# DLRM tower on one core: fewer warming products at the head, and another order of TensorE's work in tiles 1 to 3

## The chip, the cores and the metric
One core of a Trainium2 chip (trn2). The metric is the device time of one execution in microseconds (us); less is better.

## The reference
A batch of 512 samples has a dense vector of 128 numbers and 26 ids, one for each of 26 embedding tables of 1,000 to 125,000 rows by 128, all float32:

```python
e = stack([tbl_f[ids[:, f]] for f in range(26)], axis=1)      # 512 x 26 x 128
combined = concatenate([dense[:, None, :], e], axis=1)         # 512 x 27 x 128
interactions = einsum('bfd,bgd->bfg', combined, combined)      # a 27 x 27 gram matrix a sample
flat = interactions[:, iu, ju]                                 # upper triangle, 351 numbers
h = concatenate([dense, flat, dense], axis=1)                  # 607
h = maximum(h @ W_top1 + b_top1, 0)                            # 512
h = maximum(h @ W_top2 + b_top2, 0)                            # 256
y = h @ W_top3                                                 # 1
```

## The kernel before, in words
The batch is four tiles (0 to 3) of 128 samples. `cols` holds, for each tile and sample, the 27 vectors as columns; everything before it fills `cols`, everything behind it works tile by tile. Each engine runs its own list of instructions in the order written; semaphores tie the lists together.

**Head.** POOL builds an identity matrix. TensorE (PE) then multiplies it with itself, for nothing but activity: `warm_narrow(WARM_FIRST)`, 14 products of 28 columns (L415); one product that broadcasts the ids of table 0 over the partitions (L418); `warm_narrow(WARM_NARROW - WARM_FIRST)`, 21 more narrow ones (L419); `keep_warm(WARM)`, 4 wide products of 128 columns (L420). The trace records two instructions for each float32 product, so these are x28, x42 and x8.

**Resident lookups.** The nine smallest tables (1,000 rows) are loaded whole by SP's DMA queue and looked up on TensorE with one-hot matrices: for each, 24 products of 512 columns (`look_up`, L301) run over 3 bfloat16 parts of the table (its upper half, `rest`, `low`) times 8 chunks. DVE makes the eight one-hot matrices (L657), then `rest` (L669) and `low` (L674). For table 0 these two are made in two halves. A product waits for its table and one-hot chunk, and the first of a part for that part. The last three tables' lookups are cut into two halves by tile (`look_up_half`, L314), and the second halves stand between early gram matrices.

**Gathered lookups.** For the 17 other tables POOL issues 68 indirect DMAs (L257), tile by tile. They are turned on TensorE in groups (t, k) of four tables, (t, 4) of one: `transposes(t, k)` (L276) waits for its gather and for its PSUM bank, and is copied to `cols` by ACT (bank 0) or DVE (bank 1), `copy_group` (L507).

**Tiles.** For tile t: `gram_part` (L331), 64 small products in each of an early and a late part; DVE turns the gram matrices (`turn_gram`, L630) and copies the halves (`halve_gram`, L637); `turn_pairs` (L342) turns them on TensorE, ACT copies (`copy_pairs`, L541); layer 1 is `layer1_dense` (4 products) and `layer1_pairs` (12 products), both L362; its relu is ACT's (L529), for tiles 2 and 3 half of it DVE's (`relu_h1_upper`, L615); `layer2` is 8 products (L392), its relu L536; `layer3` is 2 products (L401), and DVE copies the result out (`copy_y`, L625). `layer1_dense(t)` waits for the relu of tile t-1, which frees the same PSUM. TensorE's order over the tiles is written out by hand, L433 to L500, and so are ACT's (L563 on) and DVE's (L696 on). The last tile's gram matrices are turned by DVE in two parts (L642) and halved in three (L649); `keep_warm(KEEP)` and `keep_warm(KEEP_MORE)` (L487, L489) run on TensorE meanwhile.

Of the kernel before, what the change touches and what calls it, by code (L numbers as in the profile page):

```python
# [41 lines left out]
Q = 32  # L42
# [4 lines left out]
BANKS = 2  # L47
PARTS = 3
LATE = 3
WARM = 4  # L50
WARM_NARROW = 35
WARM_FIRST = 14
KEEP = 6
KEEP_MORE = 2
BANK = 512
TABLES = 4
# [6 lines left out]
def dlrm_tower(nc, dense, ids, small_ids, small, tables, w1_dense, w1_pairs, w2, vectors, out):  # L63
# [4 lines left out]
    C1, C2 = N1 // P, N2 // P  # L68
    G = COLS
# [10 lines left out]
    with ExitStack() as ctx:  # L80
# [182 lines left out]
        def _(pe):  # L263
# [6 lines left out]
            def transposes(t, k):  # L270
                b = bank(t, k)
                pe.wait_ge(gathered[t][k], 16 * len(GROUPS[k]))
                if uses(t, k, b) > 0:
                    pe.wait_ge(group_copied[b], uses(t, k, b))
                for n, f in enumerate(GROUPS[k]):
                    last = pe.transpose(turned[:, b, n, :], rows[:, t, f - RESIDENT - 1, :], identity[:])  # L276
                last.then_inc(group_turned[b], 1)
# [48 lines left out]
            def gram_part(t, qs):  # L326

                for q in qs:
                    for k in range(QUADS):
                        one = cols[:, t, Q * k + q, :]  # L330
                        last = pe.matmul(gram_rows[Q * k:Q * (k + 1), q, 0:G], one, one[:, 0:G], start=True, stop=True)  # L331
                if qs.stop == Q:
                    last.then_inc(gram_done, 1)

            def turn_pairs(t):

                pe.wait_ge(gram_halved, t + 1)
                if t > 0:
                    pe.wait_ge(pairs_copied, t)
                    pe.wait_ge(h2_relued[1], t)  # L340
                for c in range(CHUNKS):
                    last = pe.transpose(pairs_ps[:, c * P:(c + 1) * P],  # L342
                                        halves[:, c * FIRST:(c + 1) * FIRST, :].rearrange("b a s -> b (a s)"), identity[:])
                last.then_inc(pairs_turned, 1)
# [29 lines left out]
            def layer1_pairs(t):  # L374
                pe.wait_ge(w1p_landed, 16)
                pe.wait_ge(pairs_copied, t + 1)
                for n in range(C1):
                    for c in range(CHUNKS):
                        last = layer1(n, w1p[:, c, :], pairs[:, t % 2, c, :], stop=(c == CHUNKS - 1))
                    if n % 2 == 1:  # L380
                        last.then_inc(h1_done[n // 2], 1)
# [22 lines left out]
            def keep_warm(count):  # L404

                for _ in range(count):
                    pe.matmul(turned[:, 1, 0, :], identity[:], identity[:], start=True, stop=True)  # L407

            def warm_narrow(count):

                for _ in range(count):
                    pe.matmul(turned[0:Q, 1, 0, 0:G], identity[:, 0:Q], identity[:, 0:G], start=True, stop=True)  # L412

            pe.wait_ge(identity_ready, 1)
            warm_narrow(WARM_FIRST)  # L415
# [1 line left out]
            pe.wait_ge(first16_ready, 1)  # L417
            pe.matmul(spread_ps, ones16[:], ids_first16[:], start=True, stop=True).then_inc(ids_spread, 1)  # L418
            warm_narrow(WARM_NARROW - WARM_FIRST)  # L419
            keep_warm(WARM)  # L420
            for j in range(RESIDENT):
                if j == 1:
                    transpose_dense()
# [24 lines left out]
            gram_part(1, early)  # L448
            pe.wait_ge(found_copied, RESIDENT + LATE)
            turn_pairs(0)  # L450
            transposes(2, 1)
            layer1_pairs(0)
            transposes(2, 2)
            gram_part(1, late)
            transposes(2, 3)
            layer2(0, range(C2), range(C1))
            transposes(2, 4)
            layer1_dense(1)


            pe.wait_ge(cols_zeroed, 1)
            wait_for_tile(2)
            gram_part(2, early)
            turn_pairs(1)
            layer3(0)
            transposes(3, 0)
            layer1_pairs(1)
            transposes(3, 1)
# [5 lines left out]
            transposes(3, 2)  # L474
            layer1_pairs(2)
            transposes(3, 3)
            transposes(3, 4)
            layer2(2, [0], range(C1))


            wait_for_tile(LAST)
            gram_part(LAST, early)
            layer2(2, [1], range(C1))
            layer1_dense(LAST)
            layer3(2)
            gram_part(LAST, late)
            keep_warm(KEEP)  # L487
            turn_last_pairs(0)
            keep_warm(KEEP_MORE)  # L489
# [20 lines left out]
        @block.scalar  # L510
        def _(act):
            def copy_dense():

                act.wait_ge(group_turned[0], 1)
                act.copy(dense_t[:], turned[:, 0, :, :])
                act.copy(cols[:, :, :, RESIDENT], turned[:, 0, :, :]).then_inc(group_copied[0], 1)

            def copy_groups(groups):
                for t, k in groups:
                    if bank(t, k) == 0:  # L520
                        copy_group(act, act.copy, t, k)

            def relu_h1(t, banks):

                act.wait_ge(vec_landed, 16)
                for b in banks:
                    act.wait_ge(h1_done[b], t + 1)
                    for n in (2 * b, 2 * b + 1):
                        last = act.activation(h1[:, n, :], h1_ps[n], ACT.Relu, bias=b1[:, n:n + 1])  # L529
                    last.then_inc(h1_relued[b], 1)  # L530

            def relu_h2(t, ms):

                for m in ms:
                    act.wait_ge(h2_done[m], t + 1)
                    act.activation(h2[:, m, :], h2_ps[m], ACT.Relu, bias=b2[:, m:m + 1]).then_inc(h2_relued[m], 1)  # L536

            def copy_pairs(t):

                act.wait_ge(pairs_turned, t + 1)  # L540
                act.copy(pairs[:, t % 2].rearrange("a c b -> a (c b)"), pairs_ps).then_inc(pairs_copied, 1)  # L541

            def convert_ids(j):
                act.wait_ge(wide_landed[j], 16)
                if j >= 2:
                    act.wait_ge(onehot_ready, VC * (j - 1))
                act.copy(ids16[:, j % 2, :], ids_wide[:, j % 2, :]).then_inc(ids16_ready, 1)

            def copy_found(j):

                act.wait_ge(found, j + 1)
                act.copy(cols[:, :, :, j].rearrange("d t b -> d (t b)"), found_ps[j % 2]).then_inc(found_copied, 1)  # L552

            def copy_found_half(j, h):

                act.wait_ge(found, found_count(j, h))
                act.copy(cols[:, 2 * h:2 * (h + 1), :, j].rearrange("d t b -> d (t b)"),  # L557
                         found_half_ps[h][j - FULL]).then_inc(found_copied, 1)

            act.dma_start(ids_first[:], small_ids[0:1, :]).then_inc(wide_landed[0], 16)  # L560
            act.wait_ge(ids_spread, 1)
            act.copy(ids16[:, 0, :], spread_ps).then_inc(ids16_ready, 1)  # L562
            convert_ids(1)  # L563
            for j in range(RESIDENT):
                if j == 1:
                    copy_dense()
                for t, k in beside_lookup(j):
                    copy_group(act, act.copy, t, k)
                if j + 2 < RESIDENT:
                    convert_ids(j + 2)  # L570
                if j < FULL:
                    copy_found(j)
                else:
                    copy_found_half(j, 0)
                if j == FULL + 1:
                    copy_found_half(FULL, 1)
            both = range(2)
            copy_groups([(1, 3), (1, 4)])
            copy_found_half(FULL + 1, 1)
            copy_found_half(FULL + 2, 1)  # L580
            copy_pairs(0)
            copy_groups([(2, 0), (2, 1)])
            relu_h1(0, both)
            copy_groups([(2, 2), (2, 3)])
            relu_h2(0, both)
            copy_groups([(2, 4)])
            copy_pairs(1)
            copy_groups([(3, 0)])
            relu_h1(1, both)
            copy_groups([(3, 1)])  # L590
            relu_h2(1, both)
            copy_pairs(2)
            copy_groups([(3, 2)])
            relu_h1(2, [0])
            copy_groups([(3, 3), (3, 4)])
            relu_h2(2, both)
            for c in range(CHUNKS):
                act.wait_ge(pairs_turned, TILES + c)
                act.copy(pairs[:, LAST % 2, c, :], last_pairs_ps[c]).then_inc(pairs_copied, 1)
            relu_h1(LAST, [0])  # L600
            relu_h2(LAST, [0])

        @block.vector
        def _(dve):
# [91 lines left out]
            copy_groups([(1, 3), (1, 4)])  # L696
            turn_gram(0)
            halve_gram(0)
            copy_groups([(2, 0), (2, 1), (2, 2)])
            turn_gram(1)  # L700
            copy_groups([(2, 3), (2, 4)])
            halve_gram(1)
            copy_y(0)
            copy_groups([(3, 0), (3, 1)])
# [2 lines left out]
            copy_y(1)  # L707
            relu_h1_upper(2)
            copy_groups([(3, 2), (3, 3), (3, 4)])
            copy_y(2)  # L710
            turn_last_gram(0, FIRST + SHIFTS)
            halve_last_gram(0)
            turn_last_gram(FIRST + SHIFTS, G)
            for c in range(1, CHUNKS):
                halve_last_gram(c)
            relu_h1_upper(LAST)
            relu_h2_upper(LAST)
            copy_y(LAST)
# [51 lines left out]
```

## Time and profile before

| | us |
|---|---|
| median of 3 runs | 110.89 |
| lowest, highest | 109.34, 111.20 |
| the profiled execution's own time | 110.7 |
| its span in the trace | 108.7 |

The span goes from the first to the last recorded instruction; 2.0 us of the profiled execution lie around it. Times in the rows are us from the span's start. "x24" counts instructions; a float32 product counts two.

### The profile page before, as it was taken

What the parts mean: (1) busy time and instruction counts of PE and PEld (TensorE: products, weight loads), DVE (VectorE), ACT (ScalarE), POOL (GpSimd) and SP (SyncE); (2) the same over time, 40 slices, a digit from 0 to 9 for tenths busy, and PEclk for the clock granted to TensorE, in tenths of its full rate; (3) what the DMA queues carried; (4) which work ended last, traced back from release to release, by engine and by line L of the source; (5) the groups of instructions that cost most, each with busy time, mean ns of one, the idle gap of its engine ahead of it and who ended that gap; (6) DMA issues with size and microseconds to landing.
All of it is one profiled execution on the core that took longest, in us unless ns stands there. A gap on an engine that the chain in (4) does not pass through costs nothing.

```text
span 108.7 us, 3869 instructions
## 1 busy us (share of the span) xinstructions
PE 103.4 (95%) x1699; PEld 79.0 (73%) x1699; DVE 66.5 (61%) x126; ACT 37.3 (34%) x63; POOL 65.9 (61%) x75
## 2 busy tenths in 40 slices
PE   4999999999999999999999998999999999898992
PEld 4894544545454548989888896979798989897980
DVE  5599999999999999997110650058013813118122
ACT  4220282808080807724402023415162253110330
POOL 2777777677777777777776777777777730000000
PEclk9999999999999999999999999999999999999999
DMA  2889999999999899951121222212122210000000
GB/s 43 238 255 276 216 249 240 221 240 232 233 238 225 224 288 282 261 188 50 48 53 50 54 62 65 53 50 54 54 63 65 50 48 6 6 0 6 0 0 1
DMA packets 5594, 13.55 MB, mean 125 GB/s; under 512 B 1829, under 2 KB 1829, under 8 KB 5578
## 3 DMA queue, kind: packets, MB, share of 16 engines
q1 hardware_dynamic: 3400, 8.85, 33.1%
q0 software_dynamic: 2176, 4.46, 16.4%
q8 instruction: 13, 0.21, 0.9%
q14 instruction: 3, 0.02, 0.1%
q10 hardware_dynamic: 2, 0.00, 0.0%
HBM read 13.31 MB, written 0.00 MB: 122 GB/s over the span
## 4 chain that ended last, share of the span: by engine, by line
PE 91%; DVE 3%; issue 2%; ACT 1%; POOL 0%; POOLq 0%; DVEq 0%
PE gram L301 29%; PE layer_ps L362 14%; PE gram L331 12%; PE layer_ps L314 10%; PE layer_ps L392 6%; PE turned L276 6%; PE gram L314 5%; PE turned L412 4%; PE turned L407 2%; PE layer_ps L401 2%; DVE grams L642 1%; PE layer_ps L342 1%; DVE cols L507 1%; DVE h L615 1%; ACT cols L557 1%
## 5 line engine op out<-in xcount | busy, mean ns | idle before, releaser
L257 POOL DMA_INDIRECT rows<-table,ids_sb x68 | 65.1, 957 | 21.6 <-issue 20.4
L657 DVE TENSOR_SCALAR onehot<-ids,row_number 125x512 bf16<-125x512 f16 x72 | 23.5, 394 | 1.3 <-ACT ids L562 1.3
L507 ACT COPY cols<-turned 128x512 f32<-128x512 f32 (+1 forms) x14 | 13.0, 947 | 4.7 <-PE turned L276 4.7
L331 PE MATMUL gram<-cols 128*32 128x28 f32 x1024 | 13.3, 196 | 1.1 <-DVE cols L507 0.3
L331 PEld LDWEIGHTS gram<-cols 128*32 128x32 f32 x1024 | 11.2, 109 | 3.5 <-issue 2.3
L507 DVE COPY cols<-turned 128x512 f32<-128x512 f32 (+1 forms) x6 | 5.7, 945 | 13.1 <-PE turned L276 13.1
L362 PE MATMUL layer_ps<-pairs,w1p 126*128 126x128 f32 x96 | 11.8, 277 | 0.2 <-ACT pairs L541 0.2
L552 ACT COPY cols<-gram 128x512 f32<-128x512 f32 x6 | 6.5, 1083 | 15.6 <-PE gram L301 15.6
L362 PEld LDWEIGHTS layer_ps<-pairs,w1p 126*128 126x128 f32 x96 | 11.2, 192 | 0.5 <-issue 0.4
L301 PE MATMUL gram<-onehot,table 125*128 125x512 bf16 x48 | 11.4, 381 | 0.0
L669 DVE TENSOR_TENSOR rest<-table 125x1024 f32<-125x1024 f32 (+1 forms) x10 | 11.4, 1150 | 0.0
L301 PE MATMUL gram<-onehot,rest 125*128 125x512 bf16 x48 | 11.3, 379 | 0.0
L301 PE MATMUL gram<-onehot,low 125*128 125x512 bf16 x48 | 11.3, 379 | 0.0
L674 DVE TENSOR_TENSOR low<-rest 125x1024 bf16<-125x1024 f32 (+1 forms) x10 | 11.1, 1115 | 0.3
L276 PE MATMUL turned<-identity,rows 128*128 128x128 f32 x68 | 10.4, 274 | 0.0
L630 DVE STREAM_TRANSPOSE grams<-gram 128x896 f32<-128x896 f32 x3 | 5.5, 1841 | 7.6 <-PE gram L331 7.6
L276 PEld LDWEIGHTS turned<-identity,rows 128*128 128x128 f32 x68 | 8.0, 140 | 1.5 <-issue 0.5
L301 PEld LDWEIGHTS gram<-onehot,low 125*128 125x128 bf16 x48 | 4.7, 98 | 5.7
L301 PEld LDWEIGHTS gram<-onehot,rest 125*128 125x128 bf16 x48 | 4.7, 98 | 5.7
L392 PE MATMUL layer_ps<-h,w2s 128*128 128x128 f32 x64 | 8.3, 280 | 0.1
L301 PEld LDWEIGHTS gram<-onehot,table 125*128 125x128 bf16 x48 | 4.8, 100 | 4.4 <-issue 0.2
L392 PEld LDWEIGHTS layer_ps<-h,w2s 128*128 128x128 f32 x64 | 7.6, 191 | 0.3 <-issue 0.2
(62 smaller groups left out, 99.1 us busy)
## 6 DMA issues: line engine op xcount, KB each, us to landing
table<-table SPq DMA_DIRECT2D x9, 448.0 KB
ids_wide<-small_ids SPq DMA_DIRECT2D x8, 256.0 KB, 7.8
rows<-table,ids_sb POOLq DMA_INDIRECT x68, 7.0
w1p<-w_pairs SPq DMA_DIRECT2D x1, 756.0 KB
w1d<-w_dense SPq DMA_DIRECT2D x1, 512.0 KB, 6.5
w2s<-w SPq DMA_DIRECT2D x1, 512.0 KB, 10.3
table<-table SPq DMA_DIRECT2D x9, 52.0 KB
dense_sb<-dense SPq DMA_DIRECT2D x1, 256.0 KB, 7.0
```

Of the source, the lines that this page charges most:

```text
L257: pool.indirect_dma_start(rows[:, t, n, :], None, tables[n], bass.IndirectOffsetOnAxis(ap=ids_sb[:, t, f - 1:f].bitcast(U32), axis=0)).the ...
L276: last = pe.transpose(turned[:, b, n, :], rows[:, t, f - RESIDENT - 1, :], identity[:])
L301: last = pe.matmul(found_ps[j % 2], part_of(j, part, c), onehot[:, j % HOTS, c, :], start=(part == 0 and c == 0), stop=(part == PARTS - 1 ...
L314: last = pe.matmul(found_half_ps[h][j - FULL], part_of(j, part, c), onehot[:, j % HOTS, c, h * HALF:(h + 1) * HALF], start=(part == 0 and ...
L331: last = pe.matmul(gram_rows[Q * k:Q * (k + 1), q, 0:G], one, one[:, 0:G], start=True, stop=True)
L362: return pe.matmul(h1_ps[n], weights[:, n * P:(n + 1) * P], rhs, start=start and n % 2 == 0, stop=stop, skip_group_check=True)
L392: last = pe.matmul(h2_ps[m], w2s[:, n, m * P:(m + 1) * P], h1[:, n, :], start=(n == 0), stop=(n == C1 - 1))
L507: copy(cols[:, t, :, f0:f0 + n].rearrange("d b f -> d f b"), turned[:, b, 0:n, :]).then_inc(group_copied[b], 1)
L552: act.copy(cols[:, :, :, j].rearrange("d t b -> d (t b)"), found_ps[j % 2]).then_inc(found_copied, 1)
L657: dve.tensor_scalar(onehot[:, j % HOTS, c, :], ids16[0:VP, j % 2, :], row_number[:, c:c + 1], None, ALU.is_equal).then_inc(onehot_ready, 1)
L669: dve.tensor_tensor(rest[0:VP, b, words], table_words[:, b, words], table_halves[:, b, upper], ALU.subtract).then_inc(rest_ready, 1)
L674: dve.tensor_tensor(low[:, b, words], rest[0:VP, b, words], rest_halves[:, b, upper], ALU.subtract).then_inc(low_ready, 1)
```

## The change
The head has 24 narrow products in place of 35 (14 ahead of the broadcast as before, 10 behind it in place of 21), and none of the 4 wide ones. On TensorE, in tile 1's stretch the layer 1 pairs of tile 0 and the late gram part of tile 1 come ahead of `transposes(2, 1)`, layer 2 of tile 0 comes ahead of `transposes(2, 3)`, and `layer3(0)` moves from behind `turn_pairs(1)` to ahead of tile 2's gram. In tile 3's stretch `layer1_dense(LAST)` comes ahead of `transposes(3, 4)` with 4 narrow products behind it, both halves of tile 2's layer 2 stand between the two gram parts, and `layer3(2)` stands behind the late one; then 4 wide products in place of 6. ACT and DVE copy in the order that goes with this.

```diff
--- before.py
+++ after.py
@@ -47,10 +47,10 @@
 BANKS = 2
 PARTS = 3
 LATE = 3
-WARM = 4
-WARM_NARROW = 35
+WARM_NARROW = 24
 WARM_FIRST = 14
-KEEP = 6
+KEEP = 4
+KEEP_IDLE = 4
 KEEP_MORE = 2
 BANK = 512
 TABLES = 4
@@ -406,10 +406,10 @@
                 for _ in range(count):
                     pe.matmul(turned[:, 1, 0, :], identity[:], identity[:], start=True, stop=True)
 
-            def warm_narrow(count):
+            def warm_narrow(count, into=turned[0:Q, 1, 0, 0:G]):
 
                 for _ in range(count):
-                    pe.matmul(turned[0:Q, 1, 0, 0:G], identity[:, 0:Q], identity[:, 0:G], start=True, stop=True)
+                    pe.matmul(into, identity[:, 0:Q], identity[:, 0:G], start=True, stop=True)
 
             pe.wait_ge(identity_ready, 1)
             warm_narrow(WARM_FIRST)
@@ -417,7 +417,6 @@
             pe.wait_ge(first16_ready, 1)
             pe.matmul(spread_ps, ones16[:], ids_first16[:], start=True, stop=True).then_inc(ids_spread, 1)
             warm_narrow(WARM_NARROW - WARM_FIRST)
-            keep_warm(WARM)
             for j in range(RESIDENT):
                 if j == 1:
                     transpose_dense()
@@ -448,21 +447,21 @@
             gram_part(1, early)
             pe.wait_ge(found_copied, RESIDENT + LATE)
             turn_pairs(0)
+            layer1_pairs(0)
+            gram_part(1, late)
             transposes(2, 1)
-            layer1_pairs(0)
             transposes(2, 2)
-            gram_part(1, late)
+            layer2(0, range(C2), range(C1))
             transposes(2, 3)
-            layer2(0, range(C2), range(C1))
             transposes(2, 4)
             layer1_dense(1)
+            layer3(0)
 
 
             pe.wait_ge(cols_zeroed, 1)
             wait_for_tile(2)
             gram_part(2, early)
             turn_pairs(1)
-            layer3(0)
             transposes(3, 0)
             layer1_pairs(1)
             transposes(3, 1)
@@ -474,16 +473,17 @@
             transposes(3, 2)
             layer1_pairs(2)
             transposes(3, 3)
+            layer1_dense(LAST)
+            pe.wait_ge(gram_turned, LAST)
+            warm_narrow(KEEP_IDLE, gram[0:Q, 1, 0:G])
             transposes(3, 4)
-            layer2(2, [0], range(C1))
 
 
             wait_for_tile(LAST)
             gram_part(LAST, early)
-            layer2(2, [1], range(C1))
-            layer1_dense(LAST)
+            layer2(2, range(C2), range(C1))
+            gram_part(LAST, late)
             layer3(2)
-            gram_part(LAST, late)
             keep_warm(KEEP)
             turn_last_pairs(0)
             keep_warm(KEEP_MORE)
@@ -579,11 +579,10 @@
             copy_found_half(FULL + 1, 1)
             copy_found_half(FULL + 2, 1)
             copy_pairs(0)
-            copy_groups([(2, 0), (2, 1)])
             relu_h1(0, both)
-            copy_groups([(2, 2), (2, 3)])
+            copy_groups([(2, 0), (2, 1), (2, 2)])
             relu_h2(0, both)
-            copy_groups([(2, 4)])
+            copy_groups([(2, 3), (2, 4)])
             copy_pairs(1)
             copy_groups([(3, 0)])
             relu_h1(1, both)
@@ -696,9 +695,9 @@
             copy_groups([(1, 3), (1, 4)])
             turn_gram(0)
             halve_gram(0)
-            copy_groups([(2, 0), (2, 1), (2, 2)])
+            copy_groups([(2, 0)])
             turn_gram(1)
-            copy_groups([(2, 3), (2, 4)])
+            copy_groups([(2, 1), (2, 2), (2, 3), (2, 4)])
             halve_gram(1)
             copy_y(0)
             copy_groups([(3, 0), (3, 1)])
@@ -707,12 +706,12 @@
             copy_y(1)
             relu_h1_upper(2)
             copy_groups([(3, 2), (3, 3), (3, 4)])
-            copy_y(2)
             turn_last_gram(0, FIRST + SHIFTS)
             halve_last_gram(0)
             turn_last_gram(FIRST + SHIFTS, G)
             for c in range(1, CHUNKS):
                 halve_last_gram(c)
+            copy_y(2)
             relu_h1_upper(LAST)
             relu_h2_upper(LAST)
             copy_y(LAST)
```

## Rows read from the trace of the kernel before

**Rows 1.** The page: busy time of the engines, and the shares of the chain that ended last.
```profile
PE 103.4 (95%) x1699; PEld 79.0 (73%) x1699; DVE 66.5 (61%) x126; ACT 37.3 (34%) x63; POOL 65.9 (61%) x75
...
PE 91%; DVE 3%; issue 2%; ACT 1%; POOL 0%; POOLq 0%; DVEq 0%
```

**Rows 2.** The chain of work that ended last, at the head: start us, us, what.
```profile
1.52 1.70 PE turned L412 x28
3.22 0.54 PE layer_ps L418
3.75 2.37 PE turned L412 x42
6.13 2.01 PE turned L407 x8
8.13 5.23 PE gram L301 x24
13.36 0.44 PE turned L267 x4
```

**Rows 3.** Windows of the head: us, busy time of each engine, clock, DMA share, GB/s.
```profile
2.00:5.50 3.50, 3.50 (x58) 3.01 (x57) 2.02 (x6) 1.14 (x2) 2.15 (x3) 1.00 0.85 208
```

**Rows 4.** Timeline of DVE: start us, us, engine line op out<-in xcount [idle before].
```profile
4.49 2.48 DVE L657 TENSOR_SCALAR onehot<-ids,row_number 125x512 bf16<-125x512 f16 x8 [1.34 <-ACT ids L562]
6.89 1.28 DVE L669 TENSOR_TENSOR rest<-table 125x512 f32<-125x512 f32 x2
8.10 1.28 DVE L674 TENSOR_TENSOR low<-rest 125x512 bf16<-125x512 f32 x2
9.30 2.56 DVE L657 TENSOR_SCALAR onehot<-ids,row_number 125x512 bf16<-125x512 f16 x8
11.78 1.27 DVE L669 TENSOR_TENSOR rest<-table 125x1024 f32<-125x1024 f32 x1
13.09 1.22 DVE L674 TENSOR_TENSOR low<-rest 125x1024 bf16<-125x1024 f32 x1
14.23 2.63 DVE L657 TENSOR_SCALAR onehot<-ids,row_number 125x512 bf16<-125x512 f16 x8
```

**Rows 5.** The chain again, from the pair products of tile 0 to tile 1's.
```profile
66.42 0.49 PE layer_ps L342 x3
...
66.94 0.49 ACT pairs L541
...
67.56 2.92 PE layer_ps L362 x24
...
78.31 0.53 PE layer_ps L401 x4
78.84 0.59 PE turned L276 x4
```

**Rows 6.** The chain again, around the last gram matrix.
```profile
88.58 2.69 PE layer_ps L362 x24
...
91.98 0.95 DVE cols L507
...
93.07 1.28 PE gram L331 x80
94.35 1.09 PE layer_ps L392 x8
95.44 0.89 PE layer_ps L362 x8
...
96.86 1.29 PE gram L331 x92
...
98.17 1.56 DVE grams L642
```

**Rows 7.** Timeline of POOL: the last lookup by indirect DMA.
```profile
87.28 0.94 POOL L257 DMA_INDIRECT rows<-table,ids_sb  x1 [0.30 <-issue]
```

**Rows 8.** What writes or reads the tile rows, 80 to 95 us: issue to landing.
```profile
DMA to landing us min/median/max: 2.4/2.5/3.4
```

## The prediction
> **What bounds the kernel now.** I read the page first: the shares of busy time and of the chain that ended last. PE is busy for 103.4 of 108.7 us and has 91% of the chain [rows 1]. So the end moves only with what PE has in its list or waits for, and a reordering can gain only where PE stands idle. Next the chain in order of time, at its head [rows 2]: PE works for nothing from 1.52 to 8.13 us (except the broadcast at 3.22), and from 8.13 on each resident lookup takes 5.2 us. To see what the lookup could start on, I read DVE's timeline there [rows 4] and the windows [rows 3]. Then the chain in the two places that the new order touches: from tile 0's pairs on [rows 5] and around the last gram matrix [rows 6]. Last, POOL's final gather [rows 7] and its time to landing [rows 8], since an earlier PE may run into it.
>
> **The head.** The narrow products after the broadcast cost 2.37 us for 21, 0.113 each; the four wide ones 2.01 us [rows 2]. Removed are 11 x 0.113 + 2.01 = 3.25 us. They are not all gained.
> - PE is done with the ten that are left at 3.75 + 1.13 = 4.88 us. The first product of the lookup wants the first one-hot chunk (DVE starts on it at 4.49, eight take 2.48, so about 0.31 each: 4.9) and table 0. No row shows its landing. It is not later than 6.89, where DVE takes it up [rows 4]. Between 2.0 and 5.5 us the DMA moved 3.5 x 208 KB = 0.73 MB [rows 3], the table being 0.5 MB and early in the queue; I take 5.5. So PE stands idle for 0.6 us, 4.9 to 5.5, which is new.
> - The clock. The windows print 1.00 for it from the start [rows 3], but the durations tell another story: a wide product's two instructions take 2.01/4 = 0.50 us at 6.13, while the lookup at 8.13 runs its 24 products in 5.23, as the later ones do [rows 2], at 0.216 us each. At 1.2 GHz rather than 2.4 that product would take 0.432. I read the head as running at the lower level until about 8.1 us, the higher from there. In the kernel before only filler runs at the lower level; now the lookup itself does.
> - From 5.5 to 8.1 us go 2.6/0.432 = 6 products; the 18 left take 18 x 0.216 = 3.9, to 12.0 us. DVE keeps up with that: one-hots done at 6.97, rest at 7.5 and 8.2, low at 8.7 and 9.4 [rows 4], each ahead of its part. Before, the lookup ended at 13.36. **Gain 1.35 us**, of 3.25 removed.
> - Bounds. If the clock were high from the start, the supply binds: 16 products are left when the first half of rest is there at 7.55, 7.55 + 16 x 0.216 = 11.0, a gain of 2.35. If it stayed low throughout: 5.5 + 24 x 0.432 = 15.9, a loss of 2.5. I take 1.35, nearest to the rows, which show the rise at 8.1.
>
> A rule bears on this: the Trainium skill, "TensorE: Matmul & The Clock Gate", section "Part 1: The HAM clock gate", says that the throttled state is the default, that activity lifts it, and that the warming stretch is one of time and not of a number of products. By it, taking products out doesn't shorten the slow stretch; it only fills it with real work. The durations just named agree, and the sum by a reader who counts only the products, 3.25, would be too large by 1.9.
>
> **Does the lead last through the lookups?** The next lookup would start at 12.0 + 0.44. Its one-hots are done at 11.9, rest at 13.05, wanted at 14.2; low at 14.3, wanted at 15.9 [rows 4]. DVE takes 14.23 - 9.30 = 4.93 us for a table and PE 5.18 + 0.44 = 5.62, so DVE's lead grows. Price 0.
>
> **Tile 1's stretch.** Before, turn_pairs(0) ends at 66.91, ACT copies from 66.94 for 0.49, PE takes up the pairs at 67.56 [rows 5]: 0.65 us, of which transposes(2, 1) fills 0.44 (four transposes, as at 13.36 [rows 2]). Now those stand behind, PE has nothing in the 0.65 us, and the 0.44 is paid later: **loss 0.44**. layer3(0) costs its 0.53 [rows 5] wherever it stands, but it too covered ACT's copy, behind turn_pairs(1). There transposes(3, 0) alone is left as cover, as transposes(2, 1) was before, 0.44 of 0.65 where 0.53 + 0.59 stood [rows 5]: 0.65 - 0.59 = **0.06 lost**. The copies that ACT and DVE make in another order (about 0.95 us for a group of four, as at 91.98 [rows 6]) lie beside PE's gram part, layer 2 and layer 3, and the turn of tile 1's gram now starts sooner on DVE. The nearest pinch is DVE's copy of (2, 2), behind that turn, which transposes(2, 4) needs at about the moment it is done: 0 to 0.3, taken as 0. Sum 0.5, bounds 0 (if the turn that comes sooner gives back a wait) and 0.9.
>
> **Tile 3's stretch.** Before, PE waits for DVE's copy of (3, 3), 91.98 + 0.95 and 0.14 more, and starts the gram at 93.07. From there 1.28 (early part), 1.09 (half of layer 2), 0.89 (dense), 0.53 (layer 3) and 1.29 (late part) lead to 98.15 [rows 6]. Now, with the same end of layer1_pairs(2) at 91.28: transposes(3, 3) to 91.72; dense, whose second half needs DVE's relu, there at 91.98, to 92.62; four narrow products, between 0.1 and 0.45 us, taken as 0.25; transposes(3, 4) to 93.0; ACT's copy of a group of a single table, for which no row stands here, between a quarter of the 0.95 of four and all of it, taken as 0.4; and 0.14 to the start, 93.55. From there 1.28 + 2.0 (16 instructions of layer 2) + 1.29 to 98.1. So dense and layer 3 leave the stretch, half of layer 2 enters it, and the start is 0.5 later: **about 0**, bounds -0.5 and +0.4. Behind it, DVE's turn (1.56) covers layer3(2) (0.53) and the 8 instructions of filler (at 0.11 each, as transposes of the same width at the higher level, 0.9); copy_y(2) is done long before layer 2 of the last tile asks. The last gather, issued at 87.28 [rows 7], lands 2.5 us later [rows 8], 89.8; PE asks at 93.0 less the lead. It binds only for a lead of over 3 us.
>
> **Sum.** -1.35 + 0.5 + 0 = -0.85 us. Against the profiled execution (110.7 = 108.7 of span and 2.0 around it) that is 109.9. The median before is 110.89, 0.2 above it.
>
> **Rivals.**
> 1. **The clock rises late.** The 0.6 us of idle PE, and a head with fewer products, put the rise off. For it: the rise came only after PE had run without a pause from 1.52 to 8.1, and now there is one. Against it: the lookup's 512 columns are denser work than the narrow filler. If it came as long after the lookup's first product as it came after the first product before (6.6 us), that is 12.1: 15 products by then, 9 x 0.216 more, end at 14.0, 0.65 later than before; with the 0.5 of tile 1 the time is 111.9. It decides from where the rise is later than 9.75 us (there the lead is just the 0.5). The page's section named above also has idle PE fall back to, or stay in, the throttled state; by it the pause speaks for this rival.
> 2. **The clock is high early.** The three runs before span 1.9 us; part of that may be a rise at another moment. Then the lookup is bound by DVE, ends at 11.0 to 11.5, and the time is 110.7 - 2.35 + 0.5 = 108.9, or 108.4 if tile 1's stretch costs nothing. Against: the rows show the rise at 8.1.
> 3. **The change gives nothing at the head.** Table 0 lands only where DVE takes it up (6.89), or a later wait (found copies, a group's copy) eats the lead. Then the lookup starts at 6.9: 3 products by 8.1, end at 12.7, gain 0.6; less 0.5, and 110.6. For it: no row shows the landing.
>
> **How the numbers follow.** Forecast 0.48, rival 1 0.27, rival 2 0.13, rival 3 0.12. The likeliest is 109.9; its own range is 109.2 to 110.6. The range for 8 in 10 reaches to rival 1 at 112.0 and into rival 2, 108.6. Two per cent, 2.2 us, is about what a measurement of this kernel can tell from no change: below 108.7 lies half of rival 2 and a little of the forecast, 0.10; above 113.1 only a clock that stays low to the end of the lookup, 0.05; within it 0.85.
>
> **What would show it.** Right: in the chain, the first lookup starts near 5.5 and takes 6.5 us, ending near 12.0; its early products lie 0.43 apart and the late ones 0.216; PE idles some 0.65 us for ACT's copy of the pairs of tile 0; the last gram is done 0.85 us sooner than 98.15. Wrong: a first lookup of over 8 us (rival 1) or under 5.8 (rival 2), an idle PE ahead of transposes(3, 4) that a DMA ends, or a tile 1 stretch (end of turn_pairs(0) to end of layer3(0)) that isn't longer.

## The result and the profile after

The changed kernel takes 114.56 us (median of 4 runs, 113.45 to 114.86) against 110.80 of before (median of 4, the profiled execution among them): a ratio of 1.0362, 95% interval 1.0303 to 1.0421. It is slower by 3.8 us, where 0.85 less was forecast, and lies above the range of 108.6 to 112.0. The medians given below are of all runs, but the ratios leave out those over 1.5% above the fastest of the same kernel, so the two can differ by about 1%. The profiled execution took 114.63 us with a span of 112.8.

The page of the changed kernel, to be read beside [rows 1]: busy time, the clock granted to TensorE in 40 slices of the span, the instruction queue among the DMA queues, and the shares of the chain that ended last.

```profile
PE 104.1 (92%) x1673; PEld 77.6 (69%) x1673; DVE 66.0 (58%) x126; ACT 37.7 (33%) x63; POOL 67.1 (59%) x75
...
PEclk9999999999999999999999999999769999999999
...
q8 instruction: 13, 0.21, 0.8%
...
PE 81%; DMA 8%; issue 4%; SPq 2%; DVE 2%; ACT 1%
```

PE has 81% of the chain where it had 91, mainly because this chain begins with the transfer of the dense rows. The clock, 9 in every slice of before, shows 7 and 6 in two slices past the middle. The q8 line says that 13 transfers of 0.21 MB in all, 16 KB each, brought instructions while the kernel ran. Before had the same line. I had passed over it.

The head, against [rows 2]: the chain, then PE's timeline (start us, us, engine line op out<-in xcount).

```profile
3.47 9.13 DMA dense_sb<-dense
...
12.64 0.66 PE turned L267 x4
13.30 5.18 PE gram L301 x24
```
```profile
5.14 3.60 PE L301 MATMUL gram<-onehot,table 125*128 125x512 bf16 x8 [0.18 <-DVE onehot L656]
8.53 2.02 PE L301 MATMUL gram<-onehot,rest 125*128 125x512 bf16 x8
10.39 1.89 PE L301 MATMUL gram<-onehot,low 125*128 125x512 bf16 x8
```

The lookup starts at 5.14; its first eight products take 3.4 us to the next row (0.42 each), and the sixteen behind them run at the higher level, the first of these in part. So the lookup itself pays for the slow clock, as forecast. It is done near 12.3, 1.1 us ahead of before's 13.36; PE then stands for 0.4 us until the dense rows land, at 12.60, and their four transposes take 0.66 us for 0.44. The second lookup starts at 13.30, 0.50 us ahead of before.

The middle, against [rows 5]: the chain.

```profile
65.39 0.49 PE layer_ps L342 x3
...
65.91 0.49 ACT pairs L541
...
66.53 2.92 PE layer_ps L362 x24
...
77.41 1.99 issue
...
79.79 0.48 PE layer_ps L342 x3
...
80.92 4.33 PE layer_ps L362 x24
```

The row at 77.41 is the case: PE stands idle for 1.99 us inside a gram part and waits for nothing that the profile shows ("issue"). Before has no such row over 0.10 us in a gram part; there the same part is one unbroken row of PE's timeline:

```profile
76.01 1.82 PE L331 MATMUL gram<-cols 128*32 128x28 f32 x128
```

In the changed kernel the 24 instructions at 80.92 then take 4.33 us, where those at 66.53 take 2.92. PE's timeline shows where in the gram part it stopped, and that it stopped again in the last one; the windows show the clock (last three columns: clock, DMA share, GB/s).

```profile
76.08 1.33 PE L331 MATMUL gram<-cols 128*32 128x28 f32 x98
79.40 0.39 PE L331 MATMUL gram<-cols 128*32 128x28 f32 x24 [1.99 <-issue]
...
100.40 1.01 PE L331 MATMUL gram<-cols 128*32 128x28 f32 x94
101.74 0.47 PE L331 MATMUL gram<-cols 128*32 128x28 f32 x33 [0.34 <-issue]
```
```profile
77.30:79.30 2.00, 0.11 (x12) 0.00 (x0) 0.00 (x0) 0.00 (x0) 1.52 (x2) 1.00 0.25 61
...
80.50:83.80 3.30, 3.18 (x15) 2.91 (x14) 0.00 (x0) 1.31 (x2) 2.39 (x4) 0.50 0.22 53
```

A gram part is 128 instructions of the array. The first stop comes behind 6 + 98 = 104 of tile 2's early part (the 6 stand between those of layer 3), the second behind 94 of the last late part. From 80.5 to 83.8 us the granted clock is 0.50, the lower level, behind a pause of 2 us.

The tail, against [rows 6]: the chain.

```profile
94.59 0.44 PE turned L276 x4
95.03 1.05 PE layer_ps L362 x8
96.07 0.36 PE gram L412 x8
96.44 0.26 PE turned L276
96.70 0.51 issue
97.20 1.28 PE gram L331 x80
98.48 1.98 PE layer_ps L392 x16
...
102.29 1.53 DVE grams L641
```

The last gram starts 97.20 - 94.59 = 2.61 us after layer1_pairs(2), where it was 93.07 - 91.27 = 1.80. The 0.51 us ahead of it, "issue" in the chain, is the time in which ACT copies the last group (0.37 us from 96.73).

Where the 4.1 us between the two chains lie, read off both from mark to mark:

| from, to | before | after | difference |
|---|---|---|---|
| start to second lookup | 13.80 | 13.30 | -0.50 |
| to end of turn_pairs(0) | 53.11 | 52.58 | -0.53 |
| to end of turn_pairs(1) and layer3(0) | 11.93 | 14.39 | +2.46 (1.99 the stop, 0.47 the order) |
| to start of layer1_pairs(1) | 0.58 | 0.65 | +0.07 |
| layer1_pairs(1) | 2.68 | 4.33 | +1.65 (clock) |
| to end of layer1_pairs(2) | 9.17 | 9.34 | +0.17 |
| to start of the last gram | 1.80 | 2.61 | +0.81 |
| to DVE's last turn | 5.10 | 5.09 | -0.01 (0.34 of it the second stop) |

### The profile page after: what moved, and what is told of

It is laid out like the page before. It is cut to its first block, busy times and chain, and to the rows that moved or that the text cites. A ratio compares the mean times of both kernels' runs of the same rounds, so it can differ in the third digit from the quotient of the medians.

```text
span 112.8 us, 3816 instructions
## 1 busy us (share of the span) xinstructions
PE 104.1 (92%) x1673; PEld 77.6 (69%) x1673; DVE 66.0 (58%) x126; ACT 37.7 (33%) x63; POOL 67.1 (59%) x75
## 4 chain that ended last, share of the span: by engine, by line
PE 81%; DMA 8%; issue 4%; SPq 2%; DVE 2%; ACT 1%
PE gram L301 23%; PE layer_ps L362 15%; PE gram L331 11%; PE layer_ps L314 10%; DMA dense_sb<-dense 8%; PE layer_ps L392 7%; PE turned L276 7%; PE gram L314 5%; PE layer_ps L401 2%; SPq L234 2%; DVE grams L641 1%; PE layer_ps L342 1%; PE turned L267 1%; ACT cols L557 1%; ACT pairs L541 0%
## 5 line engine op out<-in xcount | busy, mean ns | idle before, releaser
L257 POOL DMA_INDIRECT rows<-table,ids_sb x68 | 66.3, 975 | 21.8 <-issue 20.4
L656 DVE TENSOR_SCALAR onehot<-ids,row_number 125x512 bf16<-125x512 f16 x72 | 23.0, 390 | 2.7 <-ACT ids L547 1.5
L362 PE MATMUL layer_ps<-pairs,w1p 126*128 126x128 f32 x96 | 13.3, 298 | 0.8 <-ACT pairs L541 0.7
L362 PEld LDWEIGHTS layer_ps<-pairs,w1p 126*128 126x128 f32 x96 | 12.6, 212 | 1.4 <-issue 1.3
L301 PE MATMUL gram<-onehot,table 125*128 125x512 bf16 x48 | 13.1, 421 | 0.2 <-DVE onehot L656 0.2
L301 PE MATMUL gram<-onehot,rest 125*128 125x512 bf16 x48 | 11.5, 382 | 0.0
L547 ACT CAST ids<-ids_wide 128x512 f16<-128x512 int32 x8 | 5.0, 623 | 15.5 <-DMA ids_wide<-small_ids 15.5
## 6 DMA issues: line engine op xcount, KB each, us to landing
w2s<-w SPq DMA_DIRECT2D x1, 512.0 KB, 11.5
```

The source lines that it names most:

```text
L257: pool.indirect_dma_start(rows[:, t, n, :], None, tables[n], bass.IndirectOffsetOnAxis(ap=ids_sb[:, t, f - 1:f].bitcast(U32), axis=0)).the ...
L301: last = pe.matmul(found_ps[j % 2], part_of(j, part, c), onehot[:, j % HOTS, c, :], start=(part == 0 and c == 0), stop=(part == PARTS - 1 ...
L362: return pe.matmul(h1_ps[n], weights[:, n * P:(n + 1) * P], rhs, start=start and n % 2 == 0, stop=stop, skip_group_check=True)
L656: dve.tensor_scalar(onehot[:, j % HOTS, c, :], ids16[0:VP, j % 2, :], row_number[:, c:c + 1], None, ALU.is_equal).then_inc(onehot_ready, 1)
```

## The experiments

**Theory I.** TensorE's own list of instructions doesn't lie ready as a whole: it comes in blocks during the run, and where a gram part, whose 256 instructions (128 products and 128 weight loads) PE runs through in 1.3 to 2.0 us, reaches the end of a block before the next has come, the engine stops. The counts speak for it. Between the two stops stand 505 weight loads, 505 products and some 15 instructions that only wait, 1,024 or 1,025: four times 256, and 16 KB in 256 instructions is 64 bytes each. The whole list, 2 x 1,673 and 117 waits, is 13.5 such blocks, for 13 loads. By taking 15 products out of the head, 60 instructions as the trace counts them, the change moved all that is behind against the blocks. **Rival II:** the order stops the engine, as layer 3 with its waits now stands right ahead of tile 2's gram. **Rival III:** the short head does it some other way.

**e1: the new order alone.** The changed kernel with the head of before.

```diff
-WARM_NARROW = 24
+WARM = 4
+WARM_NARROW = 35
@@
             warm_narrow(WARM_NARROW - WARM_FIRST)
+            keep_warm(WARM)
```

> The changed kernel with the head of the kernel before (35 narrow and 4 wide products), so the new order alone. Theory I (TensorE's instruction list is loaded in blocks of 256 during the run; in the changed kernel the end of a block, 60 instructions further into the program by the products taken out, fell into tile 2's first gram part and the next block was not there): with the 60 instructions back, the blocks end where they did relative to the work, no stall of over 0.5 us in a gram part, clock 1.0 throughout, 110.8 + 0.5 (tile 1's uncovered copy) + 0.3 (tile 3) = 111.3 to 112.3. Rival II (the order itself stalls TensorE, because layer 3 with its wait now stands right ahead of the gram): the 2.0 us stall and the slow clock behind it stay, 114 to 115.5. Rival III (the lower head alone does it): within 0.5 of the kernel before.

112.26 us (median of 10) against 110.59, ratio 1.0096 (1.0046 to 1.0146). No stop over 0.1 us in a gram part, the clock 1.0. PE's timeline of tile 2's early part:

```profile
76.94 1.81 PE L332 MATMUL gram<-cols 128*32 128x28 f32 x128
```

Rival II falls: the same order, and the 2 us are gone.

**e2: the short head alone**, in the order of before.

```diff
-WARM = 4
-WARM_NARROW = 35
+WARM = 0
+WARM_NARROW = 24
```

> The kernel before with the head of the changed one (24 narrow, no wide), so the order of before. Theory I: the ends of blocks move 60 instructions on in the old order too; by the count of before's trace one falls some 108 instructions of TensorE's array into tile 2's early gram part, with its load asked for only just ahead of that part, and another into the last late part: stalls of about 1.9 and 0.9 us, the first perhaps with a clock that falls, less 0.5 to 1.3 of lead: 112 to 114.5. Rival II (the order): no stall, 109.5 to 110.3. Rival III (the head itself, by whatever way): 113 to 115, with the time lost at the head or in the lookups.

115.84 us (median of 4) against 110.59, ratio 1.0362 (1.0270 to 1.0454). The median is above the expected range, which ended at 114.5. PE's timeline:

```profile
75.26 1.34 PE L331 MATMUL gram<-cols 128*32 128x28 f32 x109
78.89 0.38 PE L331 MATMUL gram<-cols 128*32 128x28 f32 x19 [2.29 <-issue]
```
```profile
94.69 1.20 PE L331 MATMUL gram<-cols 128*32 128x28 f32 x118 [0.32 <-DVE cols L507]
98.32 0.35 PE L331 MATMUL gram<-cols 128*32 128x28 f32 x10 [2.43 <-issue]
...
100.46 1.70 PE L362 MATMUL layer_ps<-dense_t,w1ds 128*128 128x128 f32 x8
```

The first stop, 2.29 us, comes behind 109 instructions of tile 2's early part; the count from before's trace had said some 108. The second, 2.43 us, comes in the last tile's early part, where I had expected 0.9 in its late part. Behind it the clock falls (0.50 granted from 98.4 to 101.7 us): the eight of layer 1 take 1.70 us, 1.06 elsewhere. Behind the first stop it did not fall: the windows show 1.00 from 78.9 to 83.0 us, and the 24 instructions of the next pairs take 2.68. Rival III isn't excluded by this run, only its "at the head": the head cost nothing there.

**e3: the changed kernel and 60 instructions that do nothing.** They are waits on a semaphore that is long set, two to an instruction, where the products of 512 columns bound the engine.

```diff
+FILL = (3, 3, 3, 3)
@@
+            def fill(j, i):
+                for _ in range(FILL[j - 1] if 1 <= j <= len(FILL) and i in (4, 8, 12, 16, 20) else 0):
+                    for _ in range(2):
+                        pe.wait_ge(identity_ready, 1)
@@
                         wait_for_part(j, part, c)
+                        fill(j, part * VC + c)
```

> The changed kernel with 60 instructions put into TensorE's list that do nothing (waits on a semaphore that is long set), among the lookups of tables 1 to 4, where TensorE's array is the bound and they cost nothing. Nothing else changes. Theory I: as e1, less the lead of the head (0.5 to 1.3): no stall of over 0.5 us in the gram parts, 110.3 to 111.6. Rivals II and III: 114 to 115, as the changed kernel, since order and head are its own.

111.80 us (median of 10) against 110.59, ratio 1.0074 (1.0027 to 1.0120); 0.2 above the expected range. Sixty instructions that do nothing make the changed kernel 2.8 us faster. In the same gram part PE's timeline has one row, unbroken, and the chain has one short stop left, in the last late part:

```profile
76.69 1.81 PE L339 MATMUL gram<-cols 128*32 128x28 f32 x128
```
```profile
98.48 0.43 issue
```

**e4: the kernel before and 195 such instructions**, FILL = (8, 8, 8, 8, 7), 61 short of a block.

> The kernel before with 195 such idle instructions among the lookups of tables 1 to 5: blocks are of 256, so the ends of blocks stand where 61 instructions fewer would put them, and nothing else is changed, neither order nor head. Theory I: stalls of 1 to 2 us in tile 2's early gram part and about 1 in the last late part appear, 112.5 to 115.5. Rivals II and III: no stall, 110.8, or up to 1 more if the idle instructions cost time where they stand.

117.74 us (median of 4; the fastest 114.16) against 110.59. Nothing of the change is in this kernel, and it is as slow as the changed one or slower; the median is 2.2 above the expected range. Its clock fell to 0.50 behind both of its long stops. PE's timeline:

```profile
76.44 1.34 PE L339 MATMUL gram<-cols 128*32 128x28 f32 x109
80.09 0.38 PE L339 MATMUL gram<-cols 128*32 128x28 f32 x19 [2.30 <-issue]
```

It stops behind 109 instructions, as in e2, whose blocks end at the same place of the work. With e3 this settles it: neither head nor order is needed for the stop, and it goes with the place of the blocks.

**e9: half of the 60**, FILL = (3, 3), in the changed kernel.

> The changed kernel with 30 idle instructions among the lookups of tables 1 and 2, half of e3's 60: the end of the block stands 15 products of the array earlier in tile 2's early gram part, and what asks for the next block stands 30 instructions earlier. Theory I, with the load asked for by a place some way behind the end of the block before: the stall lies between the 2.0 us of the changed kernel and none of e3, about 1 us, and stands 30 instructions of the list earlier in the gram part; 111.5 to 113.5. Rival (the size of the list as such, or what it is aligned to in units other than 256): the 2.0 us stay, or are gone, without the place moving.

112.26 us (2 runs) against 110.47, ratio 1.0161 (1.0114 to 1.0209), clock 1.0.

```profile
76.12 0.26 PE L339 MATMUL gram<-cols 128*32 128x28 f32 x6
...
76.34 0.93 PE L339 MATMUL gram<-cols 128*32 128x28 f32 x83
78.07 0.54 PE L339 MATMUL gram<-cols 128*32 128x28 f32 x39 [0.80 <-issue]
```

0.80 us, behind 6 + 83 = 89 instructions of the array. 30 instructions in the list are 15 of the array, and 104 - 15 = 89, to the instruction.

**e8: 125 of them**, FILL = (6, 6, 6, 7), about half a block.

> The changed kernel with 125 idle instructions among the lookups, so that the ends of blocks stand about half a block ahead of where it has them. Theory I: the ends then fall 30 to 40 instructions of the array into gram parts whose block was asked for long before (3 us or more), so no stall, not even e3's 0.43 in the last gram part: 0.2 to 0.5 less than e3, 110.5 to 111.6, and a clock of 1.0. Rival (any number of idle instructions other than 60 is as bad as none): 113 or more.

111.76 us (median of 10) against 110.80, ratio 1.0064 (1.0021 to 1.0108). No stop in tile 2 nor in the last late part, but one of 0.39 in tile 1's early part, which I had not foreseen, so no gain over e3. With three lengths of filler in the changed kernel the stops follow the place of the blocks, not the number of idle instructions.

**e12: the changed kernel again.**

> The changed kernel once more, for a second profile. Theory I: the long stall stands again behind 104 products of the array in tile 2's early gram part, and the one in the last late part behind 94; the first is 1.5 to 2.3 us long. If it is behind another number of products, blocks don't set it.

113.59 us in one run, against one of 110.27, clock 0.985. PE's timeline:

```profile
75.09 1.07 PE L331 MATMUL gram<-cols 128*32 128x28 f32 x98
78.11 0.39 PE L331 MATMUL gram<-cols 128*32 128x28 f32 x24 [1.96 <-issue]
```

Again behind 6 + 98, for 1.96 us, and again behind 94 in the last late part, 0.34. A count through TensorE's recorded list says the same of all profiles: the twelve stops of over 0.3 us inside gram parts, in seven kernels, all end at instruction 193 or 194 plus a multiple of 256, counted from 0.

**What a load takes.** The trace keeps the start of each of the 13 loads. The one that the stop waited for, in the changed kernel, as the DMA view of 76.8 to 77.9 us:

```profile
q8 instruction: 1, 0.02, 5.6%
```

| kernel | load starts | PE goes on | between |
|---|---|---|---|
| changed | 76.86, 99.05 | 79.40, 101.74 | 2.54, 2.69 |
| e12 | 75.72 | 78.11 | 2.39 |
| e2 | 75.94, 95.70 | 78.89, 98.32 | 2.95, 2.62 |
| e4 | 77.73, 98.22 | 80.09, 100.56 | 2.36, 2.34 |
| e9 | 75.80 | 78.07 | 2.27 |
| e3 | 96.22 | 98.91 | 2.69 |

The transfer lasts 0.9 to 1.4 us of that. Before had passes with nothing to spare: one at 97.25, 2.50 us after the load's start, without a stop in the chain, and one at 72.25, under 3 us after its load's start, with a stop of 0.10.

The other part is when a load starts. It does so some time after the array has passed the end of the block before: 0.6 to 1.2 us mostly where that end lies in a gram part. In the changed kernel the end ahead of the first stop was passed at 73.30, in layer 2, and the load started 3.56 us later. With the 2.54 us of the table that makes 6.10, while PE needed 4.11 to the next end, at 77.41: the difference is the stop of 1.99. In the five profiles with a stop of 0.8 us or more in tile 2's early part (changed, e12, e2, e4, e9) the end ahead of it lay in layer 2 or in transposes, and the load started 2.9 to 3.8 us behind it; in the others it lay in tile 1's late gram part with 0.6 to 1.8 us, e6 below excepted. So the 15 products matter because they moved that end out of a gram part. What holds a load up there, the waits of layer 2, the dense layer and layer 3 that stand behind that end or something else, is not shown.

**e6 and e11: tile 1's part alone**, in PE's, ACT's and DVE's order; the rest as before. PE's part of the edit:

```diff
             turn_pairs(0)
-            transposes(2, 1)
             layer1_pairs(0)
-            transposes(2, 2)
             gram_part(1, late)
-            transposes(2, 3)
+            transposes(2, 1)
+            transposes(2, 2)
             layer2(0, range(C2), range(C1))
+            transposes(2, 3)
             transposes(2, 4)
             layer1_dense(1)
+            layer3(0)
...
             turn_pairs(1)
-            layer3(0)
```

> The kernel before with the new order in tile 1's stretch alone (PE, ACT, DVE), head and tile 3 as before, so that the number of instructions and the ends of blocks outside that stretch are those of before. Both theories on the cost of the order: the prediction's step, 0.44 + 0.06 = 0.5 us slower, 111.1. If tile 1 accounts for all that e1 lost (1.1): 111.7.

111.78 us (median of 10) against 110.80, ratio 1.0035 (0.9982 to 1.0087): 0.4 us by the ratio, between 0.2 faster and 1.0 slower, so not clear of none. Its profile has a stop of 0.54 us in tile 2's early part, though e1, with the same list up to there, has none: the load started at 75.74 in e6 (4.3 us after the end of the block) and at 72.85 in e1 (0.8).

> e6 once more, for a second profile of the same list of instructions. In e6 the load of a block started 4.3 us after TensorE had passed the end of the one before, and a stall of 0.54 us came in tile 2's early gram part; in e1, whose list is the same up to there, it started after 0.8 us and there was no stall. If the start of a load varies from one execution to the next: 0.8 here and no stall, or again 4.3. If the list fixes it, 4.3 and the stall of 0.54 again.

In the second profile it started 1.2 us after, and there was no stop (111.96 us, one run, against one of 110.27). So the start of a load varies between executions of one list. What it waits for stays open.

**e7: tile 3's part alone.** PE's part of the edit; `KEEP = 4` and DVE's place for `copy_y(2)` go with it.

```diff
             transposes(3, 3)
+            layer1_dense(LAST)
+            pe.wait_ge(gram_turned, LAST)
+            warm_narrow(KEEP_IDLE, gram[0:Q, 1, 0:G])
             transposes(3, 4)
-            layer2(2, [0], range(C1))
...
             gram_part(LAST, early)
-            layer2(2, [1], range(C1))
-            layer1_dense(LAST)
-            layer3(2)
+            layer2(2, range(C2), range(C1))
             gram_part(LAST, late)
+            layer3(2)
```

> The kernel before with the new order in tile 3's stretch alone (dense ahead, 4 narrow products, both halves of layer 2 between the gram parts, layer 3 behind, 4 wide products for 6). By e1's trace the start of the last gram is 0.8 later and what stands from there to its end 0.5 shorter: 0.3 slower, 110.9. The prediction's step said 0. If the blocks' ends, 8 instructions further on behind that place, bring a stall: 111.5 or more.

111.44 us (median of 10) against 110.80, ratio 1.0056 (1.0010 to 1.0102): 0.6 us slower, between 0.1 and 1.1, where 0.3 was expected. With e6's 0.4 that is e1's 1.1 by the ratios, near enough. The stop in the last late part is 0.14 here.

**e5 and e10: the short head, the order of before, and 60 idle instructions.**

> The order of before with the short head of the changed kernel, and 60 idle instructions among the lookups of tables 1 to 4, so that the ends of blocks stand as before. Theory I (instruction blocks): the stalls of e2 (2.3 and 2.4 us) and its fallen clock are gone; what is left is the true worth of the short head. In the traces so far the second lookup starts at 13.2 to 13.7 us against 13.8 to 14.5 with the long head: 0.1 to 0.8 us faster than before, 109.8 to 110.5. Rival (the short head itself costs, and the blocks are only part of it): 112 or more.

109.81 us (median of 4) against 110.80, ratio 0.9890 (0.9804 to 0.9976). No stop, and by the ratios 5.2 us (4.7%) less than e2, which differs by those 60 instructions alone. PE's timeline of the first lookup:

```profile
5.59 3.60 PE L309 MATMUL gram<-onehot,table 125*128 125x512 bf16 x8 [0.64 <-DMA table<-table]
8.98 3.04 PE L309 MATMUL gram<-onehot,rest 125*128 125x512 bf16 x8
11.85 1.89 PE L309 MATMUL gram<-onehot,low 125*128 125x512 bf16 x8
```

> e5 again, in more rounds, as the version that beats both: order of before, short head, 60 idle instructions. Theory I: no stall in a gram part over 0.3 us in any profile; 0.6 to 1.2 us (0.5 to 1.1%) below before. If e5's 1.1% was luck of the moment at which the clock rises: within 0.3%.

110.38 us (median of 12) against 110.47, ratio 0.9981 (0.9956 to 1.0007). The expected 0.6 us isn't there. By the two runs the short head is worth between nothing and 1%; no version clearly beats the kernel before.

Over all profiles the first lookup gives way to what follows at 11.5 to 13.7 us with the short head (8 profiles, mean 12.9) and at 13.2 to 14.3 with the long one (6, mean 13.8). The clock's rise, read off the products' pace, comes at another time in each: in e5 even the second eight still begin at the lower level (2.87 us between their start and the next row, 1.73 at the higher one).

## Why the prediction was wrong

- **The step that failed** is the one that isn't in it. The change part by part priced instructions taken out and moved, but not where the list is cut. The sum took "11 x 0.113 + 2.01 us" out of the head as if nothing behind it depended on how many instructions stand there. What it left out cost 1.99 + 0.34 us of stops in the changed kernel's profile and 1.65 of slow clock behind the first: 4.0 of the 4.1 us between the chains; the rest of the change nets to about nothing. e3, e4 and e9 show the first part. For the second: of the changed kernel's four runs three had a mean clock of 0.985 and took 114.5 to 114.9, one had 1.0 and took 113.45; e9's stop of 0.80 us came with a clock of 1.0. The fallen clock is no sure consequence of a long stop, as e2's first shows.
- **What I should have seen:** the q8 line of the page, 13 transfers, and that a gram part goes through a block in 1.3 to 2.0 us. That a load takes longer, and starts late behind some ends of blocks, only the runs showed. None of the rivals had it. The rival on the slower side, a clock that rises late, gave 111.9 and isn't what happened: in the profile the eight slow products were done at 8.5 us. The slow clock that cost came 70 us later. The gather at the end, for which a lead of 3 us was needed, was never the bound.
- **The head.** Mechanism right, size too large. The lookup started at 5.14 (5.5 forecast), its first products at 0.42 us (0.432), and the lead was 1.1 at the end of the lookup and 0.50 at the start of the second, not 1.35. Some 0.3 went because the clock rose a little later than in before's profile. The other 0.6 went on the dense rows, for which the sum had no term: they landed at 12.60, 2.2 us later than in before's profile, and the shorter lookup no longer hid that (e12 and e2, with the same head, have no such wait). I had taken one profile's moment of the rise, near 8.1, as the kernel's; over the profiles the mean lead is 0.8, and the measured worth by the ratios 0.2 (e10) and 1.2 us (e5).
- **Does the lead last:** yes. DVE never bound the later lookups: the lead was 0.50 at the second and 1.03 at the end of turn_pairs(0). The 0.53 more was not forecast and came in the early gram parts of tiles 0 and 1, 1.52 and 1.74 us long for 1.84 and 1.98. No run isolates it, and it is most likely scatter: the same parts differ by 0.2 to 0.3 us between the two profiles of the changed kernel.
- **Tile 1's stretch.** Forecast 0.44 + 0.06. The chains show 11.93 to 14.39 less the stop of 1.99, so 0.47, and 0.07. Right, and e6 agrees within its wide interval.
- **Tile 3's stretch.** Forecast 0, measured 0.6 (e7, 0.1 to 1.1); the rows say 0.3. The shorter stretch between gram start and end came as worked out (e1: 95.20 to 99.79, 4.59 us against 5.08). The start was mis-sized: 0.8 later, not 0.5. In the rows of the tail the dense layer took 1.05 (0.90 forecast), the narrow products 0.36 (0.25) and the last transpose 0.26 (0.13), while the wait for ACT's copy, 0.51, was forecast. The three lie where work of another shape follows; my rows held such a surcharge (four transposes in 0.59 at 78.84, in 0.44 at 13.36), and I left it out.

## What to carry to other kernels

Before you take filler out of the head of a long list, read the instruction queue among the DMA queues and find where TensorE goes from the end of one block of 256 instructions to the end of the next in less time than the next load takes. Here it took mostly 0.6 to 1.2 us to start, but up to 4.3, and 2.3 to 3 us more to come. Here a bare "issue" wait inside a row of like products was the list running dry. Then test with idle instructions: if 30 or 60 of them in a covered place move the time by microseconds, the kernel stands on the cut of its list, and comparisons of other edits mean little until that is held fixed. A kernel with a pass that has nothing to spare looks tuned, and an edit ahead of it can look harmful for no fault of its own.

## What the runs showed of the hardware

- TensorE's list came in 16 KB blocks of 256 instructions during the run, in 13 or 14 loads. Where it stopped for a block, it went on 2.3 to 2.95 us after the load had started (0.9 to 1.4 of it the transfer). The start varied between executions of one list (e6: 4.3 us after the end of the block before, e11: 1.2; e1, with the same list up to there: 0.8).
- Of six pauses of 2.0 to 2.4 us inside a gram part five were followed by a granted clock of 0.50, in the changed kernel from 80.5 to 83.8 us; e2's first, of 2.29, was not, nor was one of 0.80 (e9). The Trainium skill, "TensorE: Matmul & The Clock Gate", section "HAM oscillation — how this bites in real kernels", says that waits between bursts of products bring the engine back to the throttled state and that the next burst pays; the 24 instructions at 4.33 us for 2.68 agree with that, and e2's first pause is a case in which the next burst did not pay.
- Instructions that only wait on a semaphore already set were free where products of 512 columns bound the engine: the lookups kept their 5.18 us with 15 of them each (e3) and with 40 (e4).
